# Linear attention's features: the relu moves from ScalarE into VectorE's combination, and the cap of the exponential to GpSimd

### Which function is being tuned?

```python
def _feature_map(x):
    return jax.nn.elu(x) + 1.0
...
    q = _feature_map(proj(Wq))
    k = _feature_map(proj(Wk))
    v = proj(Wv)
    y = _causal_linear_attention(q, k, v)
    y = y.transpose(0, 2, 1, 3).reshape(b, t, H * HD)
    return y @ Wo
```

### Which lines change?

ScalarE takes the exponential alone, into one of four buffers instead of two. GpSimd waits for it and takes the minimum with one in place. VectorE's `scalar_tensor_tensor` then reads the PSUM bank, takes its maximum with zero and adds the capped exponential. The bank is given back after this instruction instead of after the exponential. The first job of a pair of scores waits for its own bank only if that bank's semaphore is another than that of the second one.

```diff
     step, c, m = job
     if step == "q":
-        return "er", 16, c + 1
+        return "comb", 16, c + 1
     if step == "kv":
-        return ("er", 16, 8 + 2 * c + m + 1) if m < 2 else ("v", 8, 2 * c + m - 1)
+        return ("comb", 16, 8 + 2 * c + m + 1) if m < 2 else ("v", 8, 2 * c + m - 1)
...
-        relu2 = fs
-        exp2 = ft
+        exp2 = [fs[:, 0, :], fs[:, 1, :], ft[:, 0, :], ft[:, 1, :]]
...
-                        if step != "sc" or m % 2 == 0:
+                        if step == "sc" and m % 2 == 0 and emptied(RING_JOBS[j - RING])[0] != emptied(
+                                RING_JOBS[j + 1 - RING])[0] or step != "sc":
                             ring_wait(j)
...
-                def relu_exp(b, m):
-
-                    wait(act, c_comb, g * 16 + m - 1)
-                    act.activation(relu2[:, m % 2, :], b[:, :], ACT.Relu)
-                    act.activation(exp2[:, m % 2, :], b[:, :], ACT.Exp).then_inc(c_er, 1)
+                def exp_of(b, m):
+
+                    wait(act, c_comb, g * 16 + m - 3)
+                    act.activation(exp2[m % 4], b[:, :], ACT.Exp).then_inc(c_exp, 1)
...
-                def combine(dst, m):
-
-                    dve.wait_ge(c_er, g * 16 + m + 1)
-                    dve.scalar_tensor_tensor(out=dst, in0=exp2[:, m % 2, :], scalar=1.0, in1=relu2[:, m % 2, :],
-                                             op0=ALU.min, op1=ALU.add).then_inc(c_comb, 1)
+                def combine(dst, b, m):
+
+                    dve.wait_ge(c_min, g * 16 + m + 1)
+                    dve.scalar_tensor_tensor(out=dst, in0=b[:, :], scalar=0.0, in1=exp2[m % 4],
+                                             op0=ALU.max, op1=ALU.add).then_inc(c_comb, 1)
...
                     hook(u)
+                    if step == "q" or (step == "kv" and m < 2):
+                        k = c if step == "q" else 8 + 2 * c + m
+                        wait_apart(pool, c_exp, g * 16 + k + 1, passed_pool)
+                        pool.tensor_scalar(exp2[k % 4], exp2[k % 4], 1.0, None, ALU.min).then_inc(c_min, 1)
+
```

More of the change, by code:

```diff
@@ L374, in build @@
         c_filled = sem("c_ring_filled")
-        c_er = sem("c_relu_exp_ready")
+        c_exp, c_min = sem("c_exp_ready"), sem("c_exp_capped")
         c_comb = sem("c_features_ready")
@@ L380, in build @@
         c_num, c_y, c_add = sem("c_numerator_ready"), sem("c_y_ready"), sem("c_state_added")
-        c_empty = {"er": c_er, "v": c_v, "kT": c_kT, "mask": c_mask, "u": c_u, "yT": c_yT}
+        c_empty = {"comb": c_comb, "v": c_v, "kT": c_kT, "mask": c_mask, "u": c_u, "yT": c_yT}
         c_den = sem("c_denominator_step")
@@ L869, in main2 @@
                     if step == "q":
-                        relu_exp(b, c)
+                        exp_of(b, c)
                     elif step == "kv" and m < 2:
-                        relu_exp(b, 8 + 2 * c + m)
+                        exp_of(b, 8 + 2 * c + m)
                     elif step == "kv":
@@ L1038, in main2 @@
                             wait(dve, c_num, g * NC * 3)
-                        combine(q2[:, c, :], c)
+                        combine(q2[:, c, :], bank[j % RING], c)
                     elif step == "kv" and m < 2:
-                        combine(k2[:, c % 2, m * 512:(m + 1) * 512], 8 + 2 * c + m)
+                        combine(k2[:, c % 2, m * 512:(m + 1) * 512], bank[j % RING], 8 + 2 * c + m)
                     elif step == "kT":
```

### What did one profiled run look like?

The page is one execution under the profiler, slowest core; times in us unless marked ns, Lnnn a source line. Parts: engine busy times, 40 slices in busy tenths (PEclk is TensorE's granted clock), DMA queues, the critical chain, the costliest instruction groups (busy, mean ns, idle before and its releaser), DMA issues.

```text
span 1598.0 us, 25811 instructions
## 1 busy us (share of the span) xinstructions
PE 1491.2 (93%) x8816; PEld 1165.8 (73%) x8816; DVE 977.9 (61%) x2358; ACT 599.9 (38%) x1115; POOL 393.3 (25%) x385
## 2 busy tenths in 40 slices
PE   8999899998899999997999989888999999889997
PEld 5666576766577777775978787868787878657775
DVE  4666666666755555555667565747575757475553
ACT  2111110114444444445343434343434343344443
POOL 2211111122455555551000000000000000145654
PEclk9999999999999999999999999999999999899999
DMA  7000000000000000001000000000000000000000
GB/s 270 1 1 1 1 0 0 1 1 0 1 1 1 1 0 0 1 1 45 1 1 1 1 2 1 2 2 1 1 2 1 1 1 1 1 1 14 14 14 14
DMA packets 3938, 16.10 MB, mean 10 GB/s; under 512 B 1544, under 2 KB 1552, under 8 KB 3088
## 3 DMA queue, kind: packets, MB, share of 16 engines
q1 hardware_dynamic: 3824, 14.63, 2.5%
HBM read 12.53 MB, written 2.10 MB: 9 GB/s over the span
## 4 chain that ended last, share of the span: by engine, by line
PE 75%; DVE 14%; issue 6%; ACT 3%; POOL 1%; DVEq 0%; DMA 0%; POOLq 0%; ACTq 0%; SPq 0%
PE bank L454 10%; PE bank L456 10%; PE bank L455 10%; PE bank L517 6%; PE bank L641 5%; PE bank L497 5%; PE bank L649 4%; PE bank L706 4%; PE bank L638 4%; PE bank L567 3%; PE bank L676 2%; PE bank L622 2%; PE bank L656 2%; PE bank L670 2%; PE bank L715 1%
## 5 line engine op out<-in xcount | busy, mean ns | idle before, releaser
L1014 DVE TENSOR_TENSOR ft<-fs,bank 128x512 f32<-128x512 f32 x192 | 132.0, 688 | 182.8 <-PE bank L456 175.7
L1259 POOL TENSOR_TENSOR h_lo<-y_or_h,h_hi 128x512 fp32r<-128x512 f32 x144 | 185.8, 1293 | 198.9 <-ACT h_hi L766 198.9
L840 ACT ACTIVATE fs<-bank 128x512 f32<-128x512 f32 x208 | 124.5, 598 | 261.7 <-PE bank L456 261.7
L454 PE MATMUL bank<-x_hi,w_hi 128*128 128x512 f32 x480 | 209.6, 437 | 7.1 <-issue 3.0
L456 PE MATMUL bank<-x_hi,w_lo 128*128 128x512 f32 x480 | 191.7, 399 | 0.0
L455 PE MATMUL bank<-x_lo,w_hi 128*128 128x512 f32 x480 | 190.7, 397 | 0.0
L641 PE MATMUL bank<-v,probs 128*128 128x65 f32 x1024 | 142.3, 262 | 0.0
L1326 POOL TENSOR_TENSOR rstd<-var,minus_half 128x4 f32<-128x4 f32 x32 | 32.5, 1017 | 427.1 <-DVE var L1221 427.1
L641 PEld LDWEIGHTS bank<-v,probs 128*128 128x128 f32 x1024 | 134.7, 192 | 0.0
L850 ACT ACTIVATE fs<-bank 128x512 f32<-128x512 f32 x128 | 78.7, 615 | 143.5 <-PE bank L456 142.9
L517 PE MATMUL bank<-probs,arena 128*128 128x128 f32 x1024 | 123.5, 276 | 0.7 <-DVE probs L960 0.7
(11 more groups left out here) (157 smaller groups left out, 2881.8 us busy)
## 6 DMA issues: line engine op xcount, KB each, us to landing
w_ffn<-in_w SPq DMA_DIRECT2D x1, 3264.0 KB, 22.4
XT<-in_x SPq DMA_DIRECT2D x1, 2048.0 KB, 11.0
out<-XT SPq DMA_DIRECT2D x8, 256.0 KB, 2.0
w_ffn<-in_w SPq DMA_DIRECT2D x1, 1728.0 KB, 7.1
w<-in_w SPq DMA_DIRECT2D x1, 1536.0 KB, 7.8
w<-in_sel SPq DMA_DIRECT2D x1, 1152.0 KB, 15.6
cst<-in_cst SPq DMA_DIRECT2D x1, 1024.0 KB, 6.6
w2o<-in_w2o SPq DMA_DIRECT2D x1, 512.0 KB, 7.7
```

The source lines that it names most:

```text
L454: pe.matmul(out_, w, x, start=start, stop=False)
L840: act.activation(fs[:, s % 2, :], bank[s % 2][:, :], ACT.Silu).then_inc(f_s[i], 1)
L1014: dve.tensor_tensor(dst, fs[:, s % 2, :], bank[2 + s % 2][:, :], ALU.mult).then_inc(f_t[i], 1)
L1259: pool.tensor_tensor(h_lo[:, s % 3, :], fh[s % 3], h_hi[:, s % 3, :].bitcast(F32), ALU.subtract).then_inc(f_hl[i], 1)
```

### What were the times without the change?

| | before |
|---|---|
| median time, 3 runs | 1598.25 us (1595.18 to 1599.53) |
| profiled execution | 1599.8 us |
| its span | 1598.0 us |
| TensorE (PE) busy | 1491.2 us, 93% |
| VectorE (DVE) busy | 977.9 us, 61% |
| ScalarE (ACT) busy | 599.9 us, 38% |
| GpSimd (POOL) busy | 393.3 us, 25% |
| ScalarE's relu, L850 | 128 times, 78.7 us |
| chain that ended last | PE 75%, DVE 14%, issue 6%, ACT 3%, POOL 1% |

### What was predicted before the run?

TensorE was taken to set the pace of the linear attention. Later bank releases (6.4 us, or 16 if the cap is dear), 2 to 4 us in projections and a 2 us credit, weighted +9 us, gave 1607 us, 8 in 10 within 1596 to 1622.

### Did it help?

Slower: a run takes 4.2% more time than it did.

The changed kernel takes 1664.43 us (median of four runs; 1660.52 to 1668.57) against 1596.72 us for the kernel before, in four runs of its own: ratio 1.0424, 95% interval 1.0392 to 1.0455. It is slower by about 68 us, far outside the predicted range of 1596 to 1622 us. The profiled execution has a span of 1662.9 us, 64.9 us more than before.

A forecast was written before the change was run, and what follows sets the result against it.

The forecast's parts named there:

- the price of the cap: GpSimd's cap, reading one tile, was put at 0.61 us like its copy, at worst 1.28 us like its two-input operation.
- the dear case: If GpSimd's cap costs 1.28 us, scores after the projections for chunk 2 lose 2 us each time, 16 us in all.
- where the delay acts: Feature banks free only after VectorE's combination; TensorE meets this where scores directly follow a later chunk's projection, 6.4 us.
- first place: Scores of chunk 1 after the projections for chunk 2 start about 0.8 us late, 8 x 0.8 = 6.4 us.
- The run of 16 projections: Longer bank holds inside runs of projections may add 0.3 us a run, 2 to 4 us.
- The credit of 2 us: Scores' 5.5 us wait for ScalarE's copies of v mostly becomes a wait for VectorE's transposed keys; 2 us gained.
- the second place: Scores of chunk 2 after the projections for chunk 3: masks come behind VectorE's routing, which hides the delay, 0 us.
- The mechanism named in the prediction: A feature bank comes free after exponential, GpSimd's cap and VectorE's combination, instead of when ScalarE's exponential ended.

### Why was the prediction wrong?

**The main cause.** The kernel became slower because GpSimd's minimum takes 1.49 us a tile (one from start to start of the next: 1.45 us), and VectorE, which needs each capped tile next, does its work in a fixed order. With GpSimd's minimum replaced by a copy, 0.61 us, and nothing else changed, the kernel took 1598.1 us instead of 1664.4, which is the time before. With the minimum on half of each tile, 0.85 us, it took 1606.4 us.

**The step that failed: the price of the cap.** The prediction took GpSimd's cap for 0.61 us, by its copy of a tile of the same shape, and bounded it by the 1.28 us of its subtraction with two inputs, on the ground that the cap reads one tile. It measured 1.49 us, above both. The number of tiles read was no measure of it, and the range was cut by that bound: 16 us for the dear case, with a range ending at 1622. At the place that the prediction worked out, where the scores of chunk 1 follow the projections for chunk 2, its chain was right and only this price was off: 0.8 us and twice the missing 0.88 us make 2.6 us, and 2.6 us a group was measured, 21 us in all. With no row for this operation on this engine, the range had to be open on the upper side. The Trainium skill ("GPSIMD Engine Reference", 4.1 Engine selection) puts one-input work on GpSimd at roughly line rate. The trace does not agree for this minimum: 1.49 us, against VectorE's 0.69 us for a combination of the same shape and 0.61 us for GpSimd's own copy. The measurement decides.

**The second step that failed: where the delay acts.** The prediction charged most of it at that first place, at 0.8 us a group, or 2 us in the dear case. There the kernel lost the 2.6 us, and then 1.3 us more in the stretch from these scores to their numerator, as TensorE's granted clock fell: it was 0.83 over the 10 us around this wait. The rest was not in the sum, or small in it (a mean of the six groups between the first and the last, times eight for the stage):

- The run of 16 projections that opens a group was given 2 to 4 us for the whole stage, but lost 2.6 us a group, 21 us in all. TensorE makes a projection in 0.70 us; GpSimd passes one tile in 1.45 us. Twelve of the 16 need a cap, 17.4 us of GpSimd's time in a run that lasted 19.7 us before. With the queries copied and only the keys capped, 0.6 us of the 2.6 us was left.
- The transposed keys behind that run waited 1.3 us a group for a bank, 10 us in all. The prediction had no term for it.
- The scores of the first chunk lost 1.3 us a group on average, and this was the clock alone. Of the six groups, four showed 7.66 to 7.68 us as before, and two 12.45 and 10.82 us; TensorE was busy without a gap in these two, at a granted clock of 0.58 and 0.68.
- The credit of 2 us, for scores that waited 5.5 us for ScalarE's copies of the values, did not show. These scores waited at their matmul for VectorE's transposed keys already in the kernel before, 3.8 us in 8 waits, and do so for 5.0 us now. With the cap left out and nothing on GpSimd, the stretch from the transposed keys to the scores took 1.47 us a group, as before.

The clock in the kernel after, over the stretch of the slow group of 12.45 us, and over the stretch with the wait at the first place (window, its length, busy us of PE, PEld, DVE, ACT and POOL with counts, granted clock, DMA share, GB/s):

```profile
924.00:938.00 14.00, 13.37 (x89) 12.70 (x88) 5.92 (x11) 2.18 (x5) 1.65 (x2) 0.63 0.00 1
944.00:954.00 10.00, 7.09 (x54) 6.16 (x54) 5.33 (x10) 2.78 (x6) 3.32 (x2) 0.83 0.01 2
```

A clock of 1.00 is the upper level, 2.4 GHz, and 0.63 a mixture of it with the lower one, 1.2 GHz. Before the first of these stretches TensorE had sat idle several times in the run of projections (17.48 us busy of 20). But in a group that kept its clock at 1.00 the same run was as idle (17.28 us busy of 20), so what made the clock fall in two of the six groups is not shown.

**The step that held in part: the second place.** The prediction said that where the scores of chunk 2 follow the projections for chunk 3, VectorE's routing hides the delay, as the masks of the scores come behind it. They still do in the kernel after, and the place it meant is the one where the scores wait 2.80 us:

```profile
967.11 2.06 PE L622 MATMUL bank<-arena 64*128 64x128 f32 x32 [2.80 <-DVE cst L1023]
...
969.89 2.48 DVE L1050 TENSOR_TENSOR probs<-bank,cst 128x512 f32<-128x512 f32 x4 [0.23 <-DVE cw L1163]
970.64 2.06 PE L649 MATMUL bank<-v,cst 128*128 128x130 f32 x16 [1.48 <-DVE probs L1050]
```

Here it took 9.4 us from the start of those projections to the state's update behind the masks, against 9.3 us before, so the delay was hidden. That held for two of the six groups. In two others the update came 0.5 us later than before, and in the last two 1.7 and 1.8 us later; the mean went from 8.4 to 9.2 us, 0.8 us a group where the prediction had 0. What outweighed this, and what the prediction didn't have, lies behind the masks: in all, the place lost 2.54 us before its scores and got back 3.71 us behind them. In the kernel before TensorE did the scores there early, and then sat idle, for 4 us in the group shown, until the masks came, and the clock fell. After, the same idle time lay in two parts, and the clock stayed up. The other kernels bear this out: where the scores waited before they started, the stretch from them to their numerator took 7.4 to 8.1 us a group, and where the banks were given back early and the scores started early again, 13.3 us with the cap and 12.0 us with a copy. The stretch behind that wait, first before, then after:

```profile
940.00:948.00 8.00, 7.54 (x47) 7.54 (x47) 4.65 (x11) 3.17 (x6) 0.00 (x0) 0.65 0.00 0
```

```profile
970.60:978.00 7.40, 7.36 (x67) 7.36 (x68) 5.09 (x13) 3.01 (x6) 0.00 (x0) 1.00 0.00 0
```

The gain is why the prediction's sum would have been wrong even at its own price. At 0.61 us it made about +7 us, and the kernel with a copy in place of the minimum measured 0 (the interval of its ratio is 0.9995 to 1.0015). In that kernel the first place lost 1.0 us a group (0.8 predicted), the run of projections 0.4 us, and the second place gained 1.5 us: 1.9 us lost before its scores, 3.4 us got back behind them.

**What the explanation first had wrong.** The mechanism named in the prediction was the bank held until VectorE has combined. It is how the wait looks in the trace, but it is the smaller part of what costs. With the banks given back after the exponential as before (ScalarE makes the relu again, and VectorE adds two tiles from SBUF), and the cap still on GpSimd, the kernel took 1668.2 us, as slow as the change. Most of the wait had moved, from the scores to the masks and the residual that VectorE makes after its combinations: the state's update waited 59.2 us for masks, against 31.7 us before the change. With a copy in place of the cap, that same arrangement took 1616.2 us. So the length of the cap costs 52 us with the banks given back early, and 66 us with the banks given back late. In its fixed order VectorE can't pass a feature that isn't capped, so a slow cap holds up all that it does next, and TensorE waits for one of these products or another. The late bank without a slow cap costs nothing on balance: with the cap left out and nothing on GpSimd, but the bank given back late, the kernel took 1587.4 us, ratio 0.9943.

**What stays open.** Why the minimum takes GpSimd 1.49 us where its copy takes 0.61 us isn't shown. How much of the 52 us comes from VectorE's two-tile combinations, which ran longer beside the cap, wasn't measured either. Nor was it tried whether another operation would cap a tile in less time. The division of the 66 us by stretch rests on six of eight groups of one trace each.

### What carries over to other kernels?

Before work goes to another engine, find a row of that very operation on that engine; a row of another operation with the same shape and the same inputs can be off by a factor of two and more, and a dearer-looking one is no upper bound. An engine that is 25% busy over the whole kernel may still be too slow for a burst: compare its time per tile with the pace at which the stage makes tiles (1.45 against 0.70 us here). And where an engine with a fixed order waits for the slow one, giving a buffer back earlier can move most of the wait instead of removing it: the slow operation cost 66 us here with the late release and still 52 us with the early one.

### What did the runs show of the hardware?

GpSimd's `tensor_scalar` with a minimum on 128x512 floats in SBUF took 1.49 us (median), more than its `tensor_tensor` subtraction of the same shape with two inputs, 1.29 us, and 2.4 times its copy, 0.61 us. On 128x256 it took 0.85 us (median), 0.64 us less than on 128x512.

VectorE's combination took 0.69 us beside a busy GpSimd when one input came from PSUM. With both inputs from SBUF it took 0.69 us in the kernel before, where GpSimd was busy for 22.6 of the stage's 621 us. Beside GpSimd's caps, in the kernel that gives the bank back early, its mean was 0.98 to 1.11 us:

```profile
L1025 DVE SCALAR_TENSOR_TENSOR cst<-arena,ft 128x512 f32<-128x512 f32 x32 | 35.6, 1111 | 12.5 <-POOL ft L1313 12.4
```

Of two that follow each other in the trace, the one that started while GpSimd was in a cap took 1.09 us, and the one that started after the last cap of its burst took 0.69 us. The Trainium skill ("SBUF — State Buffer", Who interferes with whom) says that a VectorE instruction with two inputs from SBUF contends with a GpSimd instruction that reads SBUF. The trace agrees: 0.4 us more for that combination, and none where one input came from PSUM.
